# Edge chunks of a graph layer in fp32r, added four buckets at a time

### What is the reference?

```python
w_out = segment_sum(edge_w, src); w_in = segment_sum(edge_w, dst)
c = edge_w * rsqrt(w_out[src] * w_in[dst])
deg_out = clip(segment_sum(ones, src), 1.0)
deg_in = clip(segment_sum(ones, dst), 1.0)
xs = xn * rsqrt(deg_out)[:, None]
agg = segment_sum(xs[src] * c[:, None], dst)
agg = agg * rsqrt(deg_in)[:, None]
gnn = relu(agg @ W + b)
```

### What was edited?

A chunk's matmuls are in fp32r. The weight of an edge is stored in two parts that fp32r holds exactly (`rl` columns 2 and 3), ScalarE scales the one-hots by the first (`mv_hi`), GpSimd by the second (`mv_lo`), and the two products are accumulated in PSUM by two matmuls. A third, narrow one multiplies `ohd` by the records of the chunk themselves and gathers the destination's sums. A group's PSUM banks are first zeroed by two matmuls of 264 columns, then every chunk is written at an address from a register, in the slot of its bucket among four neighbouring buckets; VectorE adds all four with one instruction of 528 columns. Blocks are 132 columns wide. One-hots are made in two instructions of 500 columns a group instead of four of 250. Groups start at tile 2, spread evenly over 144 places. TensorE and VectorE load their addresses into registers once in four groups. The loops of this stage are unrolled. Each bucket has at least one chunk. The evacuation of a projection tile goes to one buffer instead of two.

```diff
-GT0 = 3
-GL = (NGR - 2) // (2 * NT - GT0) // 2
-BW = 129
+GT0 = 2
+BW = 132
+RB = 4
...
+        rl = at(CST, [128, NCH, 4], FR, "rl")
+        ohd = at(CST + 6656, [128, 2, CG, TT + 1], FR, "ohd")
+        ohs = at(CST + 10688, [128, 2, CG, TT], FR, "ohs")
+        mv_hi = at(CST + 14688, [128, 2, CG, 128], FR, "mv_hi")
+        mv_lo = at(CST + 18784, [128, 2, CG, TT + 1], FR, "mv_lo")
+        ty = at(CST + 22816, [TT, SC], F32, "ty")
...
+        SPOTS = 8 * (2 * NT - GT0)
+
+        def groups_at(n, s):
+
+            at_ = 8 * (n - GT0) + s
+            return [k for k in range(NGR) if n >= GT0 and k * SPOTS // NGR == at_]
...
-            def weighted(p, n):
-
+            def weighted(k):
+
+                act.wait_ge(ohd_ok, k + 1)
                 for c in range(CG):
-                    if c % 2 == 0:
-                        act.wait_ge(ohd_ok, n * 2 + (1 + c // 2))
-                        act.copy(mvt[:, p, c:c + 2, TT:TT + 2], rl[:, bass.ds(n * CG + c, 2), 2:4]).then_inc(act_step, 1)
-                    act.activation(mvt[:, p, c, 0:TT], ohd[:, p, c, 0:TT], ACT.Copy,
-                                   scale=rl[:, bass.ds(n * CG + c, 1), 2]).then_inc(mv_ok, 1)
+                    act.activation(mv_hi[:, k % 2, c, 0:TT + 1], ohd[:, k % 2, c, :].bitcast(F32), ACT.Copy,
+                                   scale=rl[:, k * CG + c, 2:3].bitcast(F32)).then_inc(hi_w, 1)
 
             act.wait_ge(phiq_ok, 24)
             for n in range(2 * NT):
-                if n >= GT0:
-                    with act.Fori(0, GL) as it:
-                        for p in range(2):
...
+                for j in range(8):
+                    for k in groups_at(n, j):
+                        if k == 0:
+                            weighted(0)
+                        if k + 1 < NGR:
+                            weighted(k + 1)
+                    if n == NT - 1:
+                        split_hi(7, s0_hi, slots=(j,))
                 act.wait_ge(proj, HG * UNITS + n + 1)
-                if n >= 2:
-                    act.wait_ge(y_st[n % 2], 32 * (n // 2))
-                act.copy(t_b[0:TT, n % 2, :], P[0:TT, n % 4, :]).then_inc(g_evac, 1)
-                if n == GT0 - 1:
-                    for p in range(2):
-                        weighted(p, p)
+                if n >= 1:
+                    act.wait_ge(y_st[(n - 1) % 2], 32 * ((n + 1) // 2))
+                act.copy(ty[:, :], P[0:TT, n % 4, :]).then_inc(g_evac, 1)
...
+            for k in range(NGR):
+                pool.wait_ge(ohd_ok, k + 1)
+                nc.gpsimd.tensor_tensor(mv_lo[:, k % 2, :, :], ohd[:, k % 2, :, :].bitcast(F32),
+                                        rl[:, k * CG:(k + 1) * CG, 3:4].bitcast(F32).broadcast_to([128, CG, TT + 1]),
+                                        ALU.mult).then_inc(lo_w, 1)
...
-            v.tensor_copy(rec[:, :, 2], wc[:, :])
-            v.memset(rec[:, :, 3:4], 1.0)
+            steps.then(v.tensor_copy(rec[:, :, 2], wc[:, :]))
+            v.tensor_tensor(rec[:, :, 3], wc[:, :], rec[:, :, 2].bitcast(F32), ALU.subtract)
+            v.tensor_scalar(rec[:, :, 0:2], rec[:, :, 0:2].bitcast(F32), 1.0, None, ALU.add)
...
-            v.memset(rstd[:, 0:1], 0.0).then_inc(adj_sum, 2 * CG)
+            v.tensor_scalar(iota[:, :], iota[:, :], 1.0, None, ALU.add).then_inc(adj_sum, 1)
+            v.memset(ohd[:, :, :, TT:TT + 1].bitcast(F32), 1.0)
+            v.memset(mv_hi[:, :, :, TT + 1:TT + 2].bitcast(F32), 1.0)
+            v.memset(mv_hi[:, :, :, TT + 2:128].bitcast(F32), 0.0).then_inc(adj_sum, 1)
+            dve.wait_ge(adj_sum, 2)
             dve.wait_ge(rl_in, 16)
 
-            def one_hots(p, n, k):
-
-                a, oh, done = ((1, ohd, ohd_ok), (0, ohs, ohs_ok))[k // 2]
-                h = k % 2
-                v.tensor_tensor(oh[:, p, 2 * h:2 * h + 2, 0:TT], iota[:, None, :].broadcast_to([128, 2, TT]),
-                                rl[:, bass.ds(n * CG + 2 * h, 2), a:a + 1].broadcast_to([128, 2, TT]), ALU.is_equal).then_inc(done, 1)
-
-            off_regs = [dve.alloc_register(f"off{k}") for k in range(2 * CG)]
-
-            def offsets(n):
-
-                dve.reg_load(off_regs, offs[0:1, bass.ds(n * CG, 2 * CG)])
-                return [nc.snap(r, min_val=0, max_val=(NB - 1) * BW) for r in off_regs]
-
-            def add_blocks(p, n, at_, more=True):
-
-                dve.wait_ge(ch_mm, n + 1)
-                for c in range(CG):
-                    blk = adj[:, bass.ds(at_[CG * p + c], BW)]
-                    dve.wait_ge(adj_sum, n * CG + (2 * CG + c))
-                    v.tensor_tensor(blk, blk, P[0:TT, 4 + 2 * p + c // 2, (c % 2) * BW:(c % 2 + 1) * BW], ALU.add).then_inc(adj_sum, 1)
-                    if more:
-                        one_hots(p, n + 2, c)
-
-            for p in range(2):
-                for k in range(4):
-                    one_hots(p, p, k)
-            for k in range(2 * NT - GT0):
-                if k + GT0 == NT:
-                    split_lo(7, s0_hi, s0_lo)
-                with dve.Fori(0, GL) as it:
-                    at_ = offsets(it * 2 + 2 * GL * k)
-                    for p in range(2):
-                        add_blocks(p, it * 2 + (2 * GL * k + p), at_)
-            at_ = offsets(NGR - 2)
-            for p in range(2):
-                add_blocks(p, NGR - 2 + p, at_, more=False)
-
-            dve.wait_ge(adj_sum, NCH + 2 * CG)
+            def one_hots(k):
+
+                for a, oh, done in ((1, ohd, ohd_ok), (0, ohs, ohs_ok)):
+                    v.tensor_tensor(oh[:, k % 2, :, 0:TT], iota[:, None, :].broadcast_to([128, CG, TT]),
+                                    rl[:, k * CG:(k + 1) * CG, a:a + 1].bitcast(F32).broadcast_to([128, CG, TT]),
+                                    ALU.is_equal).then_inc(done, 1)
+
+            window = [dve.alloc_register(f"window{k}") for k in range(RB)]
+            for k in range(2):
+                one_hots(k)
+            for n in range(2 * NT):
+                for j in range(8):
+                    for k in groups_at(n, j):
+                        if k % RB == 0:
+                            dve.reg_load(window, woff[0:1, k:k + RB])
+                            first = [nc.snap(r, min_val=0, max_val=(NB - CG) * BW) for r in window]
+                        dve.wait_ge(ch_mm, k + 1)
+                        if k + 2 < NGR:
+                            one_hots(k + 2)
+                        blocks = adj[:, bass.ds(first[k % RB], CG * BW)].rearrange("p (b c) -> p b c", b=2)
+                        dve.wait_ge(adj_sum, k + 2)
+                        v.tensor_tensor(blocks, blocks, P[0:TT, 4 + 2 * (k % 2):6 + 2 * (k % 2), 0:2 * BW], ALU.add).then_inc(adj_sum, 1)
+                    if n == NT - 1:
+                        split_lo(7, s0_hi, s0_lo, (j,))
...
+            v.reciprocal(pcol[:, :], pcol[:, :])
+            v.tensor_reduce(nrm[:, 2, :], a4[:, :, :, TT + 5], X, ALU.add)
+            steps.then(v.tensor_reduce(nsc[:, 0, :], a4[:, :, :, TT + 6], X, ALU.add))
+            steps.then(v.tensor_reduce(nrm[:, 3, :], a4[:, :, :, TT + 4], X, ALU.add))
+            v.tensor_tensor(nrm[:, 2, :], nrm[:, 2, :], nsc[:, 0, :], ALU.add)
+            steps.then(v.tensor_scalar(nrm[:, 3, :], nrm[:, 3, :], pcol[:, 0:1], None, ALU.mult))
...
-            def chunk_group(p, n):
-                pe.wait_ge(adj_sum, n * CG + CG)
+            spots = [pe.alloc_register(f"spot{k}") for k in range(RB * CG)]
+            flat = P[:, :, :].rearrange("p b n -> p (b n)")
+
+            def chunk_group(k, spot):
+
+                p = k % 2
+                low = (4 + 2 * p) * 512
+                pe.wait_ge(adj_sum, k + 1)
+                for b in range(2):
+                    mm(P[0:TT, 4 + 2 * p + b, 0:2 * BW], lower[0:1, 0:TT].bitcast(BF16)[:, 0:TT],
+                       ones[0:1, 0:BW // 2].bitcast(BF16)[:, None, :].broadcast_to([1, 2, BW]),
+                       start=True, stop=True)
+                pe.wait_ge(ohd_ok, k + 1)
                 for c in range(CG):
-                    pe.wait_ge(ohs_ok, n * 2 + (1 + c // 2))
-                    pe.wait_ge(mv_ok, n * CG + (c + 1))
-                    b, a = 4 + 2 * p + c // 2, (c % 2) * BW
-                    mm(P[0:TT, b, a:a + TT + 2], ohs[:, p, c, 0:TT], mvt[:, p, c, 0:TT + 2], start=True, stop=True)
-                    ins = mm(P[0:TT, b, a + TT + 2:a + BW], ohd[:, p, c, 0:TT], mvt[:, p, c, TT:TT + 2], start=True, stop=True)
+                    mm(flat[0:TT, low + TT + 3:][:, bass.ds(spot[c], 4)], ohd[:, p, c, 0:TT], rl[:, k * CG + c, :],
+                       start=False, stop=True, skip_group_check=True)
+                pe.wait_ge(ohs_ok, k + 1)
+                pe.wait_ge(lo_w, k + 1)
+                for c in range(CG):
+                    pe.wait_ge(hi_w, k * CG + c + 1)
+                    mm(flat[0:TT, low:][:, bass.ds(spot[c], 128)], ohs[:, p, c, :], mv_hi[:, p, c, :],
```

(112 more changed lines are left out.)

### What does the profiler show before the change?

How to read it: one execution, slowest core, us unless ns; L and a number is a source line. 1 busy time by engine, 2 the same in 40 slices (tenths; PEclk the granted TensorE clock), 3 DMA queues, 4 the chain that set the end, 5 groups by cost and what they waited for, 6 DMA issues and landing times.

```text
span 1676.6 us, 25491 instructions
## 1 busy us (share of the span) xinstructions
PE 1455.0 (87%) x7996; PEld 1258.7 (75%) x7996; DVE 964.1 (58%) x2373; ACT 463.8 (28%) x1185; POOL 569.9 (34%) x474
## 2 busy tenths in 40 slices
PE   2489999879988899999987999760999999999996
PEld 2367888757878699899975777630988987987984
DVE  7956556556453578888886555394165355346341
ACT  2112011212021255655552000102143333334220
POOL 1788888888887000000001111025031231231210
PEclk9999999989999889999998999755999999999998
DMA  4222022222022300000017333307175584584541
GB/s 144 63 65 53 3 52 34 54 44 53 3 52 34 120 13 14 17 17 20 13 33 195 119 126 98 124 1 221 47 229 139 145 243 135 159 235 147 157 123 33
DMA packets 70969, 149.98 MB, mean 89 GB/s; under 512 B 20291, under 2 KB 30699, under 8 KB 70890
## 3 DMA queue, kind: packets, MB, share of 16 engines
q1 hardware_dynamic: 45281, 108.63, 20.8%
q0 software_dynamic: 23600, 38.82, 11.0%
q10 hardware_dynamic: 2009, 1.51, 0.3%
HBM read 116.24 MB, written 34.91 MB: 90 GB/s over the span
## 4 chain that ended last, share of the span: by engine, by line
PE 74%; DVE 13%; DMA 5%; issue 4%; ACT 1%; POOL 1%; DVEq 1%; ACTq 0%; SPq 0%; POOLq 0%; PEldq 0%
PE P L1193 20%; PE P L1194 19%; PE P L1195 19%; PE P L1326 7%; PE P L1327 3%; PE P L1413 1%; PE P L1372 1%; DMA yraw<-y_d 1%; DMA bq<-bqkv 1%; DVE s_lo L790 1%; PE P L1258 1%; DVE hits L1113 1%; PE P L1218 1%; PE P L1272 1%; DMA attn_d<-sa 1%
## 5 line engine op out<-in xcount | busy, mean ns | idle before, releaser
L663 POOL DMA_INDIRECT rec_d<-rec,place_e x320 | 404.5, 1264 | 136.8 <-issue 136.8
L1193 PE MATMUL P<-s_hi,xt_hi 128*125 128x512 f32 x480 | 206.3, 430 | 7.9 <-DVE s_lo L790 7.9
L1194 PE MATMUL P<-s_lo,xt_hi 128*125 128x512 f32 x480 | 194.1, 404 | 0.0
L1195 PE MATMUL P<-s_hi,xt_lo 128*125 128x512 f32 x480 | 193.5, 403 | 0.0
L674 POOL TENSOR_TENSOR xt<-xt,at 125x1024 f32<-125x1024 f32 x10 | 24.0, 2397 | 478.6 <-DMA at<-attn_d 478.6
L1326 PE MATMUL P<-mvt,ohs 128*125 128x127 f32 x832 | 180.2, 308 | 5.1 <-DVE ohs L944 4.7
L1193 PE MATMUL P<-ex_hi,s_hi 128*128 128x392 f32 x512 | 176.7, 345 | 5.3 <-PE P L1195 5.3
L1194 PE MATMUL P<-ex_lo,s_hi 128*128 128x392 f32 x512 | 175.2, 342 | 0.0
L1195 PE MATMUL P<-ex_hi,s_lo 128*128 128x392 f32 x512 | 174.6, 341 | 0.0
L725 POOL DMA_INDIRECT out<-arow,places_tok x32 | 41.3, 1289 | 336.2 <-DVE arow L1164 330.9
L960 DVE TENSOR_TENSOR adj<-adj,P 125x129 f32 x416 | 118.2, 284 | 58.1 <-PE P L1327 35.8
(11 more groups left out here) (226 smaller groups left out, 2881.3 us busy)
## 6 DMA issues: line engine op xcount, KB each, us to landing
raw<-wmain SPq DMA_DIRECT2D x32, 512.0 KB, 5.4
raw<-wpre SPq DMA_DIRECT2D x32, 512.0 KB, 5.3
raw<-wgate SPq DMA_DIRECT2D x32, 512.0 KB, 4.3
raw<-wpost SPq DMA_DIRECT2D x32, 512.0 KB, 4.6
rec_d<-rec,place_e POOLq DMA_INDIRECT x320, 2.6
attn_d<-sa SPq DMA_DIRECT2D x8, 625.0 KB
xin<-x SPq DMA_DIRECT2D x10, 448.0 KB
y_d<-t_b SPq DMA_DIRECT2D x20, 224.0 KB
```

What stands on the lines that cost most here:

```text
L663: pool.indirect_dma_start(out=rec_d, out_offset=bass.IndirectOffsetOnAxis(ap=place_e[:, k:k + 1], axis=0), in_=rec[:, k, :], in_offset=Non ...
L1193: mm(out, lh, rh, start=first, stop=False)
L1194: mm(out, lh, rl_, start=False, stop=False)
L1195: return mm(out, ll, rh, start=False, stop=last)
```

### How long did it take before?

| | us |
|---|---|
| median of three runs | 1691.87 |
| lowest and highest | 1675.93, 1692.52 |
| the profiled execution, its time | 1678.33 |
| its span | 1676.6 |
| TensorE busy in the span | 1455.0 |
| VectorE busy | 964.1 |
| ScalarE busy | 463.8 |
| GpSimd busy | 569.9 |
| chunk matmuls, first to last start | 586.5 to 873.9 |

### What happened to the run time?

Change in run time: +8.2%.

The changed kernel takes 1825.18 us (median of four runs, 1814.26 to 1843.3) against 1683.9 us before in the same comparison: a ratio of 1.0822, 95% interval 1.0697 to 1.0947. The ratio is taken without the changed kernel's slowest run. The forecast was 1675 us; the kernel is 8% slower than before and 9% above the forecast. The profiled execution has a span of 1816.0 us against 1676.6.

The account below looks back on a forecast made before the run. TensorE was taken to bound the chunk stage, VectorE close behind. At 2.55 us a group, 265 us plus 6 us of start waits made 271 us for 288, 17 us off 1692: 1675 us, range 1640 to 1712.

Parts of the forecast that it names:

- That TensorE bounds the stage: Chunk stage before the change: TensorE is the limit, busy in 283 of 288 us, with VectorE close behind.
- 2.55 us a group: Chunk stage: time taken per group of four chunks, 265 us in all, 271 us with 6 us of start waits.
- strongest way to a slower end: Chunk stage: GpSimd's product holds VectorE up, 3.25 us a group, 1742 us; slower by over 1% had 0.21 overall.
- a group's matmuls: TensorE in the chunk stage: 0.95 to 1.55 us a group, beside 0.98 us of projection.
- the narrow fp32r pass: TensorE, chunk matmuls: three fp32r passes replace four f32 ones per chunk, each 0.06 to 0.11 us.
- zeroing, taken at 2 x 0.11 us: TensorE, each group: two matmuls that zero the PSUM banks, 0.11 us each.
- Register addresses: TensorE, chunk stage: addresses from registers add perhaps 0.2 us a group.
- VectorE's one-hots and GpSimd's product excluding each other: Chunk stage: if they cannot overlap, the floor is 2.55 us a group, 2.7 us with handovers.
- 2.05 us a group: VectorE, chunk stage: one add of 0.70 us and two one-hots of 0.68 us each.
- The rival that feared GpSimd's product between the one-hots: Chunk stage: GpSimd delays VectorE each group, 338 us, 50 us more than before; slower by over 1% had 0.21 overall.
- GpSimd's product: GpSimd, each group: new product of 504 columns, about 1.2 us, from half of 2.4 us for 1024.

### Why was the prediction wrong?

The main cause: TensorE's clock. In the stage of the edge chunks it was granted 0.66 of 2.4 GHz on average (about two thirds of the time at 1.2 GHz) where it had been 0.97, and the stage went from 288 to 430 us. With each chunk's two fp32r products replaced by one f32 matmul of two passes, the clock was 0.99 and the kernel took 1683.15 us, ratio 0.9997 (0.9956 to 1.0038) to the kernel before. Of the 139 us by which the span of the profiled execution had grown, 133 went with that one edit (1816.0, 1682.9 and 1676.6 us before the change).

**That TensorE bounds the stage** was right, and stayed right: it is busy in 427 of 430 us, and VectorE waits 219 us for it.

**The step that failed.** The prediction added up 2.55 us a group, 271 us for the stage; it took 430, or 4.1 us a group. The sum priced every pass of TensorE from rows at 2.4 GHz and took that clock for given. Neither its range, 1640 to 1712 us, nor its strongest way to a slower end, 1742 us, had a clock in it. The records say that TensorE is busy all the time while it runs at 1.2 GHz, so busy time was no guard. Three kinds of passes in the changed stage were tested: fp32r products of 128 columns, which follow each other after 0.107 us although at the projection's pace (0.23 us for 512 columns) 128 columns would take 0.06 us, an estimate; matmuls of four columns, four a group; and two zeroing matmuls with one row. Matmuls of few columns are nothing new: the kernel before has eight passes of two columns a group, and its clock was 0.97. New are the type of the products and the zeroing. Each kind was taken away or altered alone. f32 products: clock 0.99, as above. Zeroing left out but for two groups: clock 0.96, 1635.34 us. Zeroing with 128 rows instead of one: 0.97, 1655.02 us. Four-column matmuls left out: 0.97, 1647.1 us. Constant addresses instead of register ones: 0.62, 1836.61 us, no help. So no one kind brought the clock down alone: each was needed, and altering any one was enough. That passes which leave TensorE's array nearly empty add up is the reading that fits these five runs and the places at which the clock rose: in the changed kernel it went up only behind two row steps of the projection in succession (23 of 33 places, and 0 of 27 behind a single one). No counter of the array's work was read, so it stays a reading. The Trainium skill ("TensorE: Matmul & The Clock Gate", HAM oscillation) ties the fall of the clock to gaps in which TensorE is idle. This case's trace agrees only that the clock has two levels: it fell here with TensorE busy in 99% of the stage.

**The work at full clock** was mis-sized too: 0.95 to 1.55 us was forecast for a group's matmuls, and it is 1.73 us, against 1.76 before. One term is the narrow fp32r pass, taken at 0.06 to 0.11 us; it is 0.107, no shorter than the f32 pass it replaces. The Trainium skill ("TensorE: Matmul & The Clock Gate", LDWEIGHTS) has a weight load at columns / 1.2 in ns, which gives an estimate of 104 ns for 125 columns. The trace agrees: products of 128 columns take 0.107 us, and four matmuls of four columns, with as many weights, take 0.46 us. The other is zeroing, taken at 2 x 0.11 us: leaving it out made a group 0.47 us shorter. More than half of that is the one-row form: with 128 rows the group is 0.25 us shorter, and the 0.10 us pause before it goes too. The Trainium skill ("TensorEngine Tiling (Array Packing)", Key Properties) says that a change of tiling mode drains TensorE; the longer time at the one-row matmuls would fit, though no row of the trace names the mode. What the rows show is that the one-row form's weights are not loaded beside the matmul before it, and those of the 128-row form are. Register addresses, taken at perhaps 0.2 us a group, cost nothing: a group and a row step at 1.2 GHz took 4.72 us with them and with constant ones.

The figure of 2.55 us a group was met by one variant: with 128-row zeroing the stage took 270 us, 2.6 us a group. That is luck in part, since 2.55 rested on VectorE's one-hots and GpSimd's product excluding each other, which did not happen.

**VectorE and GpSimd.** 2.05 us a group was forecast for VectorE, 2.06 measured (0.698 + 0.687 + 0.673). The rival that feared GpSimd's product between the one-hots did not happen: the source's one-hot, which runs beside it, takes 0.673 us, where the prediction's 0.15 us and 1.05 ns a column, from rows without GpSimd, give 0.68. GpSimd's product took 1.40 us where 1.2 was taken; whether part of that is waiting for VectorE no run here tells.

**What stays open.** The clock falls also in the kernel before with its chunks in fp32r and nothing else of the change: 1708.31 us, ratio 1.0131 (1.008 to 1.0183), clock 0.72 in the stage of its slowest run. There TensorE also waits for other engines (busy in 321 of 340 us); the changed kernel without zeroing, with as many passes a group and hardly a wait, was at 0.96. So waiting may bring the clock down as well; the two weren't separated. And filling the rows of the zeroing took its pauses away as well; which of the two the clock answered to wasn't separated. The runs with 128-row zeroing and without four-column matmuls were made on another chip, on which the kernel before took 1689.04 us and the changed kernel wasn't run, so that it has the low clock there too is taken for granted. The runs with zeroing left out, filled, or without four-column matmuls are single ones; their differences to the changed kernel, 170 us and more, are far beyond the spread of the changed kernel's own runs (1814 to 1843 us).

### What carries over to other kernels?

Before fewer or shorter passes on TensorE are counted as a gain, ask what holds each one up: here a matmul with new weights cost 0.11 us with four columns as with 128, and with 128 in fp32r as in a pass of f32. When such passes, one-row helpers and few-column matmuls come together, price the stage at both clocks and look at the granted clock rather than at busy time. Give a helper matmul all its rows, even if they are zeros: here that alone took the kernel from 1825 us (median) to 1655 (one run).

### What did the runs show of the hardware?

TensorE can be at 1.2 GHz for two thirds of 430 us while its records cover 99% of them; and a stage can sit so near the edge that one type, one operand's rows or four matmuls a group decide between 0.66 and 0.97 or more.

An f32 matmul of 128 columns and two fp32r ones of the same width hold TensorE for the same time, 0.21 us, and only the first kept the clock up here.

A pair of matmuls with one row between matmuls with 128 costs more than a pair with 128 rows: 0.10 us before it and 0.25 us in and behind it. With one-row zeroing and the f32 products the kernel took 1683 us, with 128-row zeroing and the fp32r products 1655, on two chips and at clocks of 0.99 and 0.97 in the stage: 28 us over 104 groups, 0.27 us each; by the timelines it is up to 0.35.
